# Row maxima of the first head group moved ahead of the attention stage, a new order of the projection stage, and biases added by TensorE

## The chip, the cores and the metric

The kernel runs on all 8 cores of one Trainium2 chip. Each core has two batches of its own (OWN = 2) and the first 16 rows of all 16 batches. The metric is the device time in microseconds of the slowest core; lower is better.

## The reference

Two layers on x of shape 16 x 1024 x 256. Cut to what matters:

```
xn = layernorm(x)
x  = x + L0_attn(xn) + xn @ (W + up_aux @ (lora_up @ (lora_down @ down_aux))).T + b
xn = layernorm(x)
# L1_attn: 16 heads of 16, ALiBi bias, causal, softmax
q = xn @ q_w + q_b;  k, v = split(xn @ kv_w + kv_b)
att = softmax(causal(q @ k.T / 4 + slope * (key - query)));  y = (att @ v) @ o_w + o_b
# L1_ffn: xr, xk mix each row with the row before it
r = sigmoid(xr @ W_r.T);  kk = relu(xk @ W_k.T) ** 2;  f = r * (kk @ W_v.T)
x = x + y + f
```

L0_attn works across the 16 heads of the same token in up to three rounds, each of which makes new queries, keys and values with small 16 x 16 products, and stops when the mean change is small. The kernel runs its rounds on the first 16 rows of all batches.

## The kernel before

Two programs follow each other on every core, with a handover between them: `prepare` (called the front here) and `attend` (the back).

The front does three things at once. (1) The rounds of L0_attn on the early rows, a long chain of small steps (`cen`, `var`, `root`, `dev`, `norm`, `qbd`, `qkp`, `scp`, `sub`, `exp`, `pt`, `pbd`, `pvp`, `op`, `ai`). The inverse root of the variance is made by three Newton steps on VectorE, but for the key side of rounds 1 and 2, where GpSimd makes it with one power instruction (line 1513). (2) Eight projection steps m = 0 to 7, each of 256 tokens, in the order `PLACES` = (batch 0, quarter 0), (1, 0), (0, 1), (0, 2), (0, 3), (1, 1), (1, 2), (1, 3). A step normalises x (`stats0`, `dev0`, `xn`), transposes it (`turn0`), multiplies it by the first layer's matrix (`f0`), adds the biases and x (`bias` on GpSimd, line 1524; `x1` on VectorE, line 1400), normalises and transposes again (`turn1`, `x1h`, `x1T`, `x1l`), and makes q, k, v and the three products of L1_ffn (`kk`, `r`, `kv`). Every product is three passes of fp32r matmuls with high and low parts: `by_token` and `by_dim` issue 12 matmuls of 256 columns for each. q and k are cut into three bf16 parts (`hi`, `re`, `mid`, `lo`), and stored to memory (`st`); v gets its bias on VectorE (`vb`, line 1435) and is stored (`vst`). (3) A short version of a step for the early rows once the rounds are over (names beginning with `m`), whose stores `mst` and `mrows` overwrite rows 0 to 15. When the five steps of batch 0 and `mst` of batch 0 are stored, q and k of head groups 0 and 1 of that batch are loaded back in the layout of the back (`keys` and `rests`; group 0 from SyncE's queue, group 1 from ScalarE's).

Which instruction stands where in each engine's program is decided ahead by `FrontPlan`: it takes for each operation a cost, what it depends on and a rank (100 per step, shifted by the table `SKEW`), and places, engine by engine, the ready operation of lowest rank. Each engine then runs that list in order. Projections share a ring of four PSUM banks; `RELEASE` names the step that frees a bank.

The back handles 8 groups (2 batches x 4 groups of 4 heads). For each group t: 19 units `max` (TensorE makes the masked products of the main parts in one of two banks of 1024 columns, VectorE reduces them to negated row maxima in `t_mxc`, line 2237); `join` (line 2244); GpSimd splits the maxima in three bf16 parts; TensorE turns them (`rows`), ScalarE copies them (`lift`, line 2182) and issues two DMAs that put them in extra rows of q (`spread`, line 2192). Only then can the `pair` products with the maxima subtracted run (TensorE, line 2110), followed by the exponentials on ScalarE (line 2173), masks on GpSimd, `weigh` with v (line 2126), and an output projection per batch. Here too the order is written ahead, by `plan`, which lets the maxima of later groups run beside the pairs of earlier ones; while no `rows` has been placed, it fills idle time of TensorE with matmuls on a constant (`warm`, line 2140).

Of the kernel before, what the change touches and what calls it, by code (L numbers as in the profile page):

```python
# [14 lines left out]
FP32 = mybir.dt.float32  # L15
# [22 lines left out]
GH = 4  # L38
# [98 lines left out]

NC = B * DC
# [10 lines left out]
def width(it):  # L149
# [3 lines left out]

FRONT_HOP = 60
FRONT_TAIL = {"PE": 178, "ACT": 131, "DVE": 100, "POOL": 70, "SP": 2200}
HOLD = 0.00
SKEW = {"stats0": 1037, "dev0": -573, "xn": 621, "turn0": -155, "xTh": -164, "xTl": 383, "f0": -508, "bias": 208,
        "x1": 1265, "stats1": -169, "x1n": 693, "turn1": -56, "x1h": -1361, "x1T": -818, "gap": -125, "v": -44,
        "vt": 1264, "lat": -1526, "pick": -338, "latp": -40, "vst": 2433, "cen": -1153, "mixl": 497, "root": 597,
        "const": 1407, "x1st": -44, "sqr": 654, "kv": 67, "fst": 309, "gate": -105, "marks": -878, "again": 717,  # L160
        "relu": 1984, "mix": -229, "var": -53, "re": 292, "ksl": -2255, "x": 628, "mid": 494, "st": 962,
        "vb": 414, "mixh": 101, "mrows": 1172, "rests": -158, "keys": 155, "sq": 498, "k": -56, "q": -319,
        "kk": -1513, "dif": 58, "whi": -509, "ffn": 221, "r": 35, "small": 473, "dev1": 53, "mst": -218,
        "hi": -1090, "sqf": -768, "wlo": -366, "more": 187, "x1l": 371, "lo": -504}


class FrontPlan:
# [9 lines left out]
    def order(self):  # L177
# [10 lines left out]
        free = {n: 0.0 for n in left}  # L188
        placed = {n: [] for n in left}
        ring = self.ring = []  # L190
        while any(left.values()):
# [4 lines left out]
            for engine, waiting in left.items():  # L196
# [8 lines left out]
                cost = self.ops[e[2]][1]  # L205
                soon = [s for s in waiting if begin < s[0] < begin + HOLD * cost and s[1] < e[1] - 50]
# [7 lines left out]
            left[engine] = [e for e in left[engine] if e[2] != key]  # L214
            if key[0] in IN_RING:
                ring.append(key)
# [12 lines left out]
def front_steps():  # L229
# [23 lines left out]
    op("POOL", 7500, -500, ("marks",), ("rows", "rstd"), ("tsc", 1))  # L253
    for n in range(2 * EARLY):
        op("POOL", 2200, -450 + n, ("gap", n), ("rows", "rstd"), ("tsc", 1))
# [8 lines left out]
    op("DVE", 700, 15, ("small",), ("in", "weights"))  # L264
    op("PE", 600, c(0, 0), ("rows", "turn"), ("rows", "norm"), ("in", "early"))
    op("DVE", 600, c(0, 2), ("rows", "xT"), ("rows", "turn"))
    op("PE", 1800, c(0, 1), ("first", 1), ("rows", "xT"))
    op("PE", 1800, c(0, 3), ("first", 0), ("rows", "xT"))
    op("PE", 1800, c(0, 5), ("first", 2), ("rows", "xT"), ("centre", 1))
# [48 lines left out]
    def attention(it):  # L318
# [26 lines left out]
        if full:  # L345
            op("DVE", dve(width(it + 1)), r + 4, ("cur", 0, it + 1), ("ai", it))
# [2095 lines left out]
```

## Time and profile before

| | |
|---|---|
| time before, median of 2 runs | 468.46 us (462.75 and 474.18) |
| the profiled execution | 457.88 us |
| its span on the slowest core, 7 | 456.1 us; the other cores 451.4 to 455.5 us |
| busy on core 7: TensorE, VectorE, ScalarE, GpSimd | 416.8, 348.3, 268.8, 197.1 us |
| front / back on core 7 | about 0 to 202 / 202 to 456 us |

The profile is of one execution. Busy time of an engine is the time in which its records show it at work; matmuls overlap in the pipeline, so one's shown duration is longer than the distance to the next. Times below are microseconds from the start of the span of core 7.

### The profile page before, as it was taken

How to read it: one execution, taken by the hardware profiler on the slowest of the kernel's cores; microseconds unless marked ns; L12 is line 12 of the kernel's file. 1: busy time of each engine (PE TensorE's matmuls, PEld its weight loads, DVE VectorE, ACT ScalarE, POOL GpSimd, SP SyncE). 2: the span in 40 equal slices, each digit the busy share in tenths (PEclk: the TensorE clock that was granted, in tenths of full speed). 3: DMA queues.
4: the chain of work that ended last, by engine and by line, in shares of the span. 5: the costliest groups of instructions: out<-in, count | busy, mean ns of one | idle time of the engine just before them, and what ended most of it. 6: DMA issues, size and time to landing. Idle time of an engine off the chain costs nothing.

```text
span 456.1 us, 9572 instructions; the slowest of 8 cores (451.4 to 456.1 us)
## 1 busy us (share of the span) xinstructions
PE 416.8 (91%) x3691; PEld 262.8 (58%) x3691; DVE 348.3 (76%) x646; ACT 268.8 (59%) x574; POOL 197.1 (43%) x304
## 2 busy tenths in 40 slices
PE   9967799799998997989969998999999999999995
PEld 9744698799887997963333433444343443463253
DVE  2496889999988854559968898999989999950212
ACT  1154576478555653740037686877778678858860
POOL 1195369545744612753001332773424221423770
PEclk9965768778887877999959999999999999999999
DMA  6901304232233339963860056241506000015111
GB/s 167 218 14 27 97 1 142 66 97 76 89 117 101 110 51 220 263 189 83 152 165 1 15 139 203 74 97 50 118 22 148 4 1 4 1 50 185 48 47 46
DMA packets 50318, 42.19 MB, mean 92 GB/s; under 512 B 10118, under 2 KB 42880, under 8 KB 50272
## 3 DMA queue, kind: packets, MB, share of 16 engines
q1 hardware_dynamic: 48420, 39.78, 33.0%
q10 hardware_dynamic: 1852, 1.80, 1.8%
q8 instruction: 29, 0.48, 0.4%
q14 instruction: 17, 0.14, 0.1%
HBM read 26.08 MB, written 15.01 MB: 90 GB/s over the span
## 4 chain that ended last, share of the span: by engine, by line
PE 47%; DVE 3%; ACT 2%; DMA 1%; issue 1%; ACTq 1%; POOL 0%; DVEq 0%
PE t_r L2110 15%; PE t_y L2126 14%; PE t_a L2060 9%; PE t_r L2140 3%; PE t_a L2090 3%; DVE t_mxc L2237 2%; ACT t_prob L2173 1%; PE t_a L2066 1%; DMA t_q<-t_mrows 1%; PE t_r L2135 1%; ACTq L2192 1%; DVE t_yT L2261 0%; DVE t_ysw L2250 0%; PE t_r L2076 0%; DVE t_o L2272 0%
## 5 line engine op out<-in xcount | busy, mean ns | idle before, releaser
L2173 ACT ACTIVATE t_prob<-t_r 128x512 f32<-128x512 f32 (+2 forms) x320 | 152.3, 563 | 55.8 <-PE t_r L2110 55.2
L2237 DVE TENSOR_REDUCE t_mxc<-t_a 128x2 f32<-128x1024 f32 (+3 forms) x152 | 169.7, 1159 | 16.5 <-PE t_a L2066 12.5
L2110 PE MATMUL t_r<-t_q,t_k 122*128 122x128 bf16 (+1 forms) x576 | 90.5, 280 | 6.0 <-DMA t_q<-t_mrows 2.9
L2325 POOL TENSOR_SCALAR_AFFINE_SELECT t_prob<-t_prob 128x512 f32<-128x512 f32 x64 | 40.3, 636 | 89.6 <-ACT t_prob L2173 89.6
L2126 PE MATMUL t_y<-t_prob,t_v 128*32 128x512 f32 (+3 forms) x768 | 77.0, 495 | 0.6 <-POOL t_prob L2325 0.5
L2110 PEld LDWEIGHTS t_r<-t_q,t_k 122*128 122x128 bf16 (+1 forms) x576 | 38.9, 99 | 57.9 <-ACT t_prob L2173 35.0
L2060 PE MATMUL t_a<-t_k,t_q 51*128 51x128 bf16 (+3 forms) x576 | 57.8, 277 | 4.2 <-DVE t_mxc L2237 2.1
L2060 PEld LDWEIGHTS t_a<-t_k,t_q 51*128 51x128 bf16 x576 | 21.3, 94 | 56.0 <-DVE t_mxc L2237 32.2
L2126 PEld LDWEIGHTS t_y<-t_prob,t_v 128*32 128x32 f32 x768 | 17.5, 108 | 21.5 <-issue 13.2
L799 PE MATMUL f_b<-f_x1s,f_w_hi 128*128 128x256 f32 x128 | 28.9, 326 | 0.0
L2250 DVE STREAM_TRANSPOSE t_ysw<-t_y 128x512 f32<-128x512 f32 x16 | 11.3, 709 | 21.2 <-PE t_y L2126 21.2
L1542 POOL TENSOR_TENSOR f_part<-f_rest,f_part 128x512 bf16<-128x512 f32 x16 | 19.4, 1218 | 17.7 <-ACT f_part L1102 17.7
L2066 PE MATMUL t_a<-t_markk,t_markq 64*128 64x128 bf16 x256 | 24.8, 219 | 0.0
L1537 POOL TENSOR_TENSOR f_mixs<-f_mix,f_mixs 128x512 fp32r<-128x512 f32 x16 | 20.5, 1290 | 9.3 <-ACT f_mixs L1084 9.3
L799 PEld LDWEIGHTS f_b<-f_x1s,f_w_hi 128*128 128x128 f32 x128 | 24.2, 235 | 0.3
L1519 POOL TENSOR_TENSOR f_rstd<-f_ve,f_neghalf 128x2 f32<-128x2 f32 x16 | 12.9, 805 | 22.6 <-DVE f_ve L1181 22.6
L2347 POOL TENSOR_TENSOR t_yn<-t_ysw,t_rec 128x256 f32<-128x256 f32 x16 | 10.0, 623 | 25.2 <-DVE t_rec L2254 25.2
L799 PE MATMUL f_b<-f_x1s,f_w_lo 128*128 128x256 f32 x64 | 20.3, 317 | 0.0
L792 PE MATMUL f_b<-f_w_hi,f_xT 128*128 128x256 f32 x64 | 17.0, 347 | 3.2 <-DVE f_xT L1392 3.2
L2182 ACT CAST t_mrows<-t_r 96x128 bf16<-96x128 f32 x8 | 2.1, 263 | 28.7 <-PE t_r L2076 28.5
L1097 ACT ACTIVATE f_part<-f_b,f_columns 128x256 bf16<-128x256 f32 x32 | 13.4, 470 | 7.7 <-PE f_b L799 7.6
L1531 POOL TENSOR_TENSOR f_dif<-f_x1T 128x512 f32<-128x512 f32 x8 | 10.4, 1302 | 17.4 <-ACT f_edge L1079 17.4
(277 smaller groups left out, 852.1 us busy)
## 6 DMA issues: line engine op xcount, KB each, us to landing
scr_q<-f_part SPq DMA_DIRECT2D x16, 192.0 KB, 2.6
scr_k<-f_part SPq DMA_DIRECT2D x16, 192.0 KB, 2.8
t_q<-scr_q SPq DMA_DIRECT2D x14, 192.0 KB, 4.9
t_k<-scr_k SPq DMA_DIRECT2D x14, 192.0 KB, 5.4
t_q<-scr_q SPq DMA_DIRECT2D x42, 64.0 KB
t_k<-scr_k SPq DMA_DIRECT2D x42, 64.0 KB
scr_values<-f_v SPq DMA_DIRECT2D x8, 272.0 KB, 2.8
t_v<-scr_values SPq DMA_DIRECT2D x8, 272.0 KB, 5.8
```

Source lines behind the costliest of these rows:

```text
L792: mm = pe.matmul(bk[:, t * D:(t + 1) * D], src_[y][:, k, t * P:(t + 1) * P], weight[z][:, k, :], start=(n == 0), stop=(n == len(TERMS) - 1))
L799: mm = pe.matmul(bk[:, c * size:(c + 1) * size], weight[z][:, k, c * P:(c + 1) * P], src_[y][:, k, 0:size], start=(n == 0), stop=(n == len ...
L1537: i = pool.tensor_tensor(mixs[1][:, j, :, :], mix[:, j, :, :], mixs[0][:, j, :, :].bitcast(FP32), ALU.subtract)
L1542: i = pool.tensor_tensor(part[:, slot_of(n, m), place(n, 2), :, :], rest[:, n, :, :], part[:, slot_of(n, m), place(n, 1), :, :], ALU.subtract)
L2060: mm = pe.matmul(bank[:, 512 * e + at + lo:512 * e + at + hi], q[z][main, head, i * P:(i + 1) * P], k[z][main, head, k0 + lo:k0 + hi], sta ...
L2066: mm = pe.matmul(bank[:, 512 * e + at + far:512 * e + at + w], q_mark[marks, :], k_mark[marks, :], start=False, stop=True)
L2090: mm = pe.matmul(abank[n % A_SLOTS][:, i * D:(i + 1) * D], y[:, f, q0:q0 + P], w[:, f, :], start=(k == 0), stop=(k == len(terms) - 1))
L2110: mm = pe.matmul(ring[n % RING_BANKS][:, at * w + lo:at * w + hi], k[z][0:depth, head, j * P:(j + 1) * P], q[z][0:depth, head, q0 + lo:q0 ...
L2126: mm = pe.matmul(ybank[32 * h:32 * h + 32, q0 - 512 * c:q0 - 512 * c + w], v[t % BUFS][:, (j * GH + h) * VW:(j * GH + h) * VW + 32], prob[ ...
L2173: nc.scalar.activation(prob[:, at % SLOTS, h0:h0 + m, 0:w], ring[n % RING_BANKS][:, 0:m * w].rearrange("p (h n) -> p h n", h=m), ACT.Exp). ...
L2237: V.tensor_reduce(out, data, AX.X, ALU.max, negate=True).then_inc(s_au, 1)
L2325: pool.affine_select(piece, piece, [[0, GH], [1, P]], ALU.is_ge, zero, base=0, channel_multiplier=-1).then_inc(s_mask, 1)
```

## The change

- The functions of the row maxima (`max_units`, `max_cost`) move ahead of the front, with two new ones, `max_matmuls` and `max_reduced`. The front gets for group 0 all 19 units as steps `mxp` (TensorE, in the PSUM banks `low` that the rounds used) and `mxr` (VectorE); `mxp` needs the `keys` loads of group 0 and the end of the `m` steps. `t_mxc` is kept from the front to the back and preset by GpSimd (`mxset`). The back's plan starts with these units done.
- SyncE's program of the back waits until group 0's maxima have been spread before it loads the keys of groups 2 and 3; the plan's landing times are other ones.
- GpSimd's `bias` is gone. The row of biases is made into a high and a low part (`brows`, some ten VectorE instructions, once), and `by_token` begins `f0` and `v` with one more matmul for each 128 tokens (four per step, 32 in all). `vb` has no sum left and becomes two ScalarE copies per step instead of four VectorE sums.
- `root` of the key side in rounds 1 and 2 goes from GpSimd to VectorE's Newton steps.
- `x1l` reads the transposed block from PSUM instead of `x1T`, and frees the bank of `turn1` in its place.
- New costs, `HOLD`, `SKEW` and a term for a port shared by VectorE and GpSimd in `FrontPlan`: a new order on every engine. A branch that would put filling matmuls in idle stretches of TensorE comes with it, and `FILL = 0.0` leaves it without effect.

```
+FRONT_UNITS = NU
+HOLD = 0.14
+FILL, MAX_RANK = 0.0, 700
+PORT = {"root", "wide", "qbd", "pbd", "cur", "tsc", "mix", ...}
...
+    for u in range(FRONT_UNITS):
+        op("PE", 0.4167 * width_ + 5 * more / 4 + 100, MAX_RANK + u, ("mxp", u), ("keys", 0, 0), ("keys", 1, 0), ("const", 0), ...
+           ("mrelu",), ("mgate",), ("mffn",), ("mvb",), ("mre", "k"), ("mre", "q"), *last_of(("mxr", u - 2)))
+        op("DVE", 65 + 2 * len(two) * sum(e[2] for e in pieces) * 1.042, MAX_RANK + u, ("mxr", u), ("mxp", u), ("mxset",))
...
-        op("DVE", dve(512), r(18), ("vb", m_), ("v", m_), ("v_ones",), *L(("vst", m_ - 2)))
+        op("ACT", 550, r(18), ("vb", m_), ("v", m_), ("v_ones",), *L(("vst", m_ - 2)))
...
-RELEASE = {"turn0": "xTl", "f0": "x1", "turn1": "x1T", "v": "vb", ...}
+RELEASE = {"turn0": "xTl", "f0": "x1", "turn1": "x1l", "v": "vb", ...}
...
+                    if row_ is not None:
+                        pe.matmul(bk[:, t * D:(t + 1) * D], which[:, :], row_[:, :], start=True, stop=False)
...
+                elif kind == "mxp":
+                    if m == 0:
+                        pe.wait_ge(s_main_in[0], 16 * MAIN_LOADS)
...
+                    if m > 1:
+                        after(pe, seen, ("mxr", m - 2))
+                    mm = max_matmuls(pe, low[m % 2], early_q[0], early_k[0], scr["t_markq"], scr["t_markk"], m)
...
+                elif kind == "mxr":
+                    after(dve, seen, ("mxp", m), ("mxset",))
+                    i = max_reduced(V, mxc[:, 0, :, :], low[m % 2], m)
...
+            sp.wait_ge(s_m[0], 32)
             for t in range(EARLY, BUFS):
```

## Rows read from the trace of the kernel before

**Rows 1.** The cores: span, mean granted TensorE clock.
```profile
core 3: 451.4 us, clock 0.949
core 7: 456.1 us, clock 0.895
```

**Rows 2.** Windows of core 7: stretch, length, busy PE, PEld, DVE, ACT, POOL; clock, DMA.
```profile
0.00:60.00 60.00, 47.67 (x299) 38.70 (x299) 39.10 (x131) 23.27 (x44) 26.84 (x92) 0.79 0.40 99
60.00:160.00 100.00, 92.68 (x766) 85.51 (x766) 91.41 (x248) 63.40 (x141) 60.90 (x54) 0.77 0.30 91
160.00:202.00 42.00, 36.35 (x258) 35.24 (x256) 22.34 (x62) 23.48 (x53) 16.97 (x16) 0.83 0.74 177
202.00:227.00 25.00, 24.27 (x212) 9.17 (x212) 24.05 (x24) 0.23 (x1) 8.34 (x12) 1.00 0.60 132
227.00:234.00 7.00, 2.65 (x28) 1.43 (x29) 4.76 (x6) 0.04 (x1) 0.00 (x0) 0.65 0.79 187
234.00:400.00 166.00, 164.19 (x1727) 67.68 (x1727) 152.37 (x161) 125.90 (x268) 60.28 (x100) 0.98 0.26 65
400.00:456.00 56.00, 49.00 (x413) 25.09 (x410) 14.29 (x19) 32.53 (x68) 23.83 (x30) 0.99 0.23 77
```

**Rows 3.** Timeline of VectorE (DVE) from the front's end: start, us, instruction, idle before.
```profile
200.71 0.69 DVE L1448 SCALAR_TENSOR_TENSOR f_ffn<-f_gate,f_b 128x512 f32<-128x512 f32 x1 [1.90 <-PE f_b L792]
202.27 0.17 DVE L2275 MEMSET t_mxc<- 128x128 f32 x1 [0.87 <-PEq L474]
203.12 21.65 DVE L2237 TENSOR_REDUCE t_mxc<-t_a 128x8 f32<-128x1024 f32 x20 [0.68 <-PE t_a L2066]
224.68 0.18 DVE L2244 TENSOR_TENSOR t_mx<-t_mxc 128x32 f32<-128x32 f32 x1
224.78 6.99 DVE L2237 TENSOR_REDUCE t_mxc<-t_a 128x4 f32<-128x1024 f32 x7
235.51 1.23 DVE L2237 TENSOR_REDUCE t_mxc<-t_a 128x2 f32<-128x1024 f32 x1 [3.75 <-PE t_a L2066]
```

**Rows 4.** The chain that ended last, around the first pairs: start, us, what.
```profile
227.96 5.29 DMA t_q<-t_mrows
233.38 1.44 PE t_r L2110 x6
```

**Rows 5.** Waits from 160 to 203: who waited for whom, us, times, longest.
```profile
DVE f_ffn L1448 <- ACT f_gate L1120: 4.9, 1, 4.9
PEld f_b L792 <- DVE f_xT L1392: 3.4, 1, 3.4
```

**Rows 6.** Timelines of ScalarE's and SyncE's DMA queues: start, us, line, what is issued.
```profile
167.86 0.36 ACTq L129 DMA_DIRECT2D t_q<-scr_q  x1
...
175.24 0.47 SPq L113 DMA_DIRECT2D t_q<-in_q_pos  x1
...
180.79 1.35 SPq L118 DMA_DIRECT2D t_k<-scr_k  x3
```

**Rows 7.** The page's DMA issues: count, KB, median us to landing.
```profile
t_k<-scr_k SPq DMA_DIRECT2D x14, 192.0 KB, 5.4
scr_q<-m_part SPq DMA_DIRECT2D x4, 12.0 KB, 2.3
```

**Rows 8.** Groups of instructions, 0 to 202: count, busy us, mean ns, idle before.
```profile
L1435 DVE TENSOR_TENSOR f_v<-f_b,f_vbias 128x128 f32<-128x128 f32 x32 | 7.0, 279 | 2.5 <-PE f_b L792 2.5
L1097 ACT ACTIVATE f_part<-f_b,f_columns 128x256 bf16<-128x256 f32 x32 | 13.4, 470 | 7.7 <-PE f_b L799 7.6
```

**Rows 9.** The bias line on GpSimd: duration in ns, min/median/max.
```profile
L1524 POOL TENSOR_TENSOR f_x<-f_x,f_bias x8: 1272/1289/3466, 43.5 to 153.2; 128x512 f32<-128x512 f32 x8
```

**Rows 10.** Window, instructions of tile c_root alone: busy DVE, POOL; clock, DMA.
```profile
0.00:202.00 202.00, 12.27 (x34) 7.24 (x2) 0.79 0.42 111
```

**Rows 11.** Window, instructions of tile t_a alone: busy PE, PEld, DVE; clock, DMA.
```profile
202.00:224.70 22.70, 9.15 (x132) 4.47 (x132) 21.59 (x20) 1.00 0.59 137
```

**Rows 12.** Timeline of TensorE, matmuls of 256 columns at two moments: start, us shown.
```profile
178.02 0.41 PE L792 MATMUL f_b<-f_w_lo,f_xT 128*128 128x256 f32 x1
...
178.66 0.41 PE L792 MATMUL f_b<-f_w_lo,f_xT 128*128 128x256 f32 x1
...
191.39 0.28 PE L799 MATMUL f_b<-f_x1s,f_w_lo 128*128 128x256 f32 x1
...
191.75 0.28 PE L799 MATMUL f_b<-f_x1s,f_w_lo 128*128 128x256 f32 x1
```

More of the change, by code:

```diff
@@ new lines, with max_cost @@
+MAX_UNITS = max_units()
+NU = len(MAX_UNITS)
+GROUPS = NG * OWN
+PAIRS = [(r, range(h, h + n)) for r in range(NQ) for n in (1 + (KEY_QUADS[r][3] <= 256),) for h in range(0, GH, n)]
+NPAIR = len(PAIRS)
+FIRST_PAIR = [min(x for x, p in enumerate(PAIRS) if p[0] == r) for r in range(NQ)] + [NPAIR]
+DIAGONAL = [r for r, (j, c, q0, w) in enumerate(KEY_QUADS) if q0 == j * P]
+LAST_QUAD = [QT // 2 - 1, NQ - 1]
+def max_cost(u):
+    pieces, two = MAX_UNITS[u]
+    width = sum(w + P * near for i, k0, w, near in pieces) * len(two)
+    return width, 4 * len(two) * sum(1 + near for i, k0, w, near in pieces)
@@ L205, in order @@
                 cost = self.ops[e[2]][1]
+                if (engine == "POOL" or engine == "DVE" and e[2][0] in PORT) and port > begin:
+                    begin = port
                 soon = [s for s in waiting if begin < s[0] < begin + HOLD * cost and s[1] < e[1] - 50]
@@ L214, in order @@
             left[engine] = [e for e in left[engine] if e[2] != key]
+            if engine == "POOL" or engine == "DVE" and key[0] in PORT:
+                port = begin + self.ops[key][1]
+            idle = begin - free[engine]
+            if FILL and engine == "PE" and placed["PE"] and idle > 700 and len(ring) < len(IN_RING) * STEPS:
+                if len(ring) < PROJECT_BANKS or opens < free["PE"] + 200:
+                    placed["PE"].append(("fill", len(ring), min(24, int(FILL * (idle - 300) / 220))))
             if key[0] in IN_RING:
@@ L456, in front_steps @@
     return fp
-RELEASE = {"turn0": "xTl", "f0": "x1", "turn1": "x1T", "v": "vb", "kk": "relu", "r": "gate", "kv": "ffn"}
+RELEASE = {"turn0": "xTl", "f0": "x1", "turn1": "x1l", "v": "vb", "kk": "relu", "r": "gate", "kv": "ffn"}
 def released(key):
@@ L829, in _ @@
                 kind, m = key[0], key[-1]
+                if kind == "fill":
+                    at, count = key[1:]
+                    nxt = in_ring[at]
+                    if nxt in before_in_ring:
+                        after(pe, seen, released(before_in_ring[nxt]))
+                    elif bank_of[nxt] is high[3]:
+                        after(pe, seen, ("lora", 5))
+                    for _ in range(count):
+                        mm = pe.matmul(bank_of[nxt][:, 0:P], ones[:, :], ones[:, :], start=True, stop=True)
+                    mm.then_inc(s_pe, 1)
+                    continue
                 if kind in IN_RING:
@@ L1393, in _ @@
                 elif kind == "x1":
-                    after(dve, seen, ("f0", m), ("bias", m))
+                    after(dve, seen, ("f0", m), ("dev0", m))
+                    if m < 2:
+                        after(dve, seen, *[("wlo", i) for i in range(1, len(PRODUCTS))])
                     if m > 1:
@@ L1665, in stream @@
         return self.now
[L1669 to L1676 removed]
+FIRST_LOAD, SECOND_LOAD, FIRST_VALUES, RESIDUAL_LOAD = 0, 9000, 5000, 13000
 def plan(watch=None):
@@ L1782, in plan @@
     rank = 0
+    for u in range(FRONT_UNITS):
+        pl.done["max", 0, u] = 0.0
+    maxima_in(0)
     def cost(kind, x):
```

339 lines of the change are left out of this document (174 added, 165 removed).

## The prediction

> **What bounds the kernel now.** I read the cores first: they end within 5 us of each other, at nearly one clock [rows 1], so one core's account serves, and I take core 7, which sets the time. The windows come next [rows 2]. From 60 to 160, VectorE is busy 91.4 of 100 us and TensorE 92.7, at a granted clock of 0.77: the body of the front has two engines near their limit. From 160 to 202 VectorE falls to 22.3 of 42 us. From 202 to 227 it is VectorE alone: one run of 20 row-maximum reductions takes 21.65 us with no gap, starting 0.85 us after its first instruction of the back, and the join of group 0 follows at 224.68 [rows 3]. TensorE shows 24.3 of 25 us there, but only 9.15 us of it belong to the maxima [rows 11]; the rest is the warm filler. After the join comes a pure wait: the chain has the 12 KB DMA of the split maxima landing for 5.29 us, and the first pair product starts at 233.38 [rows 4], 8.70 us after the join. From 234 to 400 TensorE is full (164.2 of 166 us) and VectorE close (152.4) [rows 2]; the tail is shorter on both. So 31 us, from 202.3 to 233.4, go by before the steady stage starts, and about 22 of them are work that VectorE could only do earlier where it is idle.
>
> **The back.** The change takes 19 of the 20 reductions out of that run: 19/20 of 21.65 is 20.6 us. The join can then stand where VectorE's first instruction stands now, at 202.27, in place of 224.68: 22.4 us [rows 3]. The 8.7 us from join to first pair stay, as nothing in split, turn, lift and DMA changes. SyncE now holds the key loads of groups 2 and 3 back until that DMA has landed, so it could go quicker: a 12 KB store took 2.3 us [rows 7], which would give 3 us; two loads of values still go ahead of it. I take none of the 3 and keep them for the range. Against it, the lead on group 1: before 233.4 eight of its reductions are done (one of the 20, and seven more [rows 3]); after, about 8 us hold seven. One reduction more in the full stage costs 1.1 us. The keys of group 2 start 9 us later against the handover; the loads of one group take some 11 us of issue and land 5.4 us later [rows 7], about when group 1's maxima run out. Lower end 0, upper 4 us; I take 0.5, since the pair products of group 0 still fill TensorE then. Back: 22.4 - 1.1 - 0.5 = 20.8 us saved, from 18 to 25.
>
> The warm filler goes with the maxima it filled. The row shows that it did not carry over anyway: the clock is 1.00 through it and 0.65 from 227 to 234, while TensorE stands behind the maxima's DMA [rows 2]; the first pairs already begin throttled. So I price its loss at 0, at most 3 us (some 6 us at the lower level, 1.2 GHz, beyond what is paid now). The Trainium skill ("TensorE: Matmul & The Clock Gate", section "What's actually happening") says that throttled is the default state and activity releases it, which speaks against taking filler away; by it the same 6 us at half rate would cost 3, and by the row above nothing.
>
> **The front, on VectorE.** Its ledger to 202 is 39.1 + 91.4 + 22.3 = 152.8 us busy [rows 2], so 49.2 idle: 20.9 before 60, 8.6 to 160, 19.7 after. The change adds the maxima, 20.6. It adds two roots: what touches `c_root` on VectorE takes 12.3 us for four roots, copies that stay included [rows 10], so 3.1 each at most and about 2 at least: 5 for the two (4 to 6). The bias rows are some ten instructions at about 0.28 us, from the 128x128 sums [rows 8]: 2.5 (1.5 to 4). It removes `vb`, 7.0 [rows 8]. Sum: 152.8 + 20.6 + 5 + 2.5 - 7.0 = 173.9 us. If the idle time before 160 stays (29.5) and of the 19.7 behind it 6 remain as latency between the last steps, the front ends at 173.9 + 29.5 + 6 = 209.4, 7.4 us later than 202. Ends: if the new order also takes 6 us out of the earlier idle time, growth is 1; if 14 of the last 19.7 remain, it is 15.
>
> **The same on TensorE.** 32 more matmuls of 256 columns. Three of them take 0.64 us at 178 and 0.36 us at 191 [rows 12]: 0.213 and 0.12 each, so 3.8 to 6.8 us, twelve of them after 160. The maxima bring at most 9.15 [rows 11]. TensorE's busy time after 160 becomes 36.4 + 9.2 + 1.4 = 47 us, an end no sooner than 207: near VectorE's, below it, so VectorE's decides.
>
> **Edits at nothing.** ScalarE gets 16 copies at about 0.47 us [rows 8], 7.5 us; it is busy 63 of 100 us [rows 2], and they are work of a free engine. That cover is gone while its queue issues loads: from 167.86 [rows 6] it leaves VectorE waiting 4.9 us and TensorE 3.4 [rows 5]; this wait is there already. `x1l` from PSUM is the same 512 columns as `xTl`; it holds a bank some 0.7 us longer, in a ring of four. `bias` takes 8 x 1.29 us from GpSimd [rows 9], which had 61 of 100 us and is no bound [rows 2]. One bias ran 3.47 us instead of 1.29 [rows 9]: something made it wait. The Trainium skill ("SBUF — State Buffer", section "Who interferes with whom") says that a VectorE instruction with two SBUF inputs contends with a GpSimd instruction that reads SBUF; by it the eight fewer readers could give VectorE back some 2 us, and the row alone gives none. The branch for fillers has no effect.
>
> **The sum.** 20.8 - 7.4 = 13.4 us saved: 457.9 becomes 444.5, 2.9% less. The timed runs before are 462.75 and 474.18, median 468.46, so their quicker one lies 1.1% above the profiled execution and the median 2.3%. I put the forecast between the profiled scale and that: 444.5 x 1.006 = 447 us.
>
> **The rivals.**
> (a) The new order pays in itself: its costs and its term for the shared port fit the chip better, the early-row rounds finish sooner, and the 19.7 idle us after 160 take all the maxima. For: VectorE waits 4.9 us for one gate and TensorE 3.4 for one transpose there [rows 5], single waits of a bad placement. Growth 0 or less: 457.9 - 21 to 25 = 433 to 437. Chance 0.20.
> (b) The keys of group 0 come too late. They are loaded by SyncE's queue behind `rests` and `mrows`: issued from 175.24 to 182.1 [rows 6], landed about 5.4 later [rows 7], 187. With the same landing, VectorE has 20.6 us of maxima and some 7 of the last steps still to do: the front ends at 215, growth 13, 2 more for imperfect packing; gain 5 to 8: 450 to 453, no change to be told. For: the rank of `keys` is still behind that of `rests`; against: the plan has the maxima on its path now, which it hadn't. Chance 0.25.
> (c) Slower. TensorE runs its list in order, and the first `mxp` waits for those keys. If the plan, which believes in a landing 2.2 us after issue, puts it before most of the last three steps, their products stand behind a blocked engine until 187, and 33 us of them come after, with 7 to 9 of maxima: 229, growth 27, no gain (459). It decides from a block of 20 us on; each us beyond is lost; at 9 more it is past 2%: 468. For: ScalarE's and SyncE's queues are late against such a belief already; against: the step order leaves much work ranked before it. Chance 0.10.
> (d) The forecast itself, growth 3 to 11, 440 to 449 in the profiled scale: 0.45.
>
> **The numbers.** A measurement of this kernel can tell about 2%, 9.2 us, from no change. (a) and (d) lie beyond it, (b) within, (c) half within: faster 0.65, same 0.28, slower 0.07. The range takes in (a) and (b) and the scale from the profiled run to the median: 433 less 1 to 453 x 1.023 = 463, 432 to 463; what is left out is most of (c).
>
> **What the profile after should show.** The reductions run of 20 is gone from the first 25 us of the back, and first pairs start about 8.7 us after a join that is among VectorE's first instructions there. Front end at 205 to 213. VectorE's busy share after 160 at 85% or more. The steady stage unchanged in length: from first pair to end 222 to 225 us (456.1 - 233.4 = 222.7). I am wrong if TensorE shows a wait of over 5 us before its first maximum; if the front grows by over 12 us; or if the stage behind the first pair grows because the keys of group 2 are late.

## The result: 1.0% slower, and the profile after

The changed kernel takes 466.15 us (median of 27 runs, 463.93 to 479.59) against 463.40 for the kernel before in runs on the same chips (26 runs, 458.35 to 475.96). The ratio is 1.0101, 95% interval 1.0077 to 1.0125: slower by a small amount that is clear of noise, though less than the 2% below which the prediction speaks of no change, and 19 us above the forecast of 447. In one experiment below (`FRONT_UNITS = 0` set in the fastest version) some cores ran at a lower granted clock in every execution, so its undisturbed cores are read instead of its ratio.

The cores first; they lie close together again, and core 2 sets the time.

```profile
core 0: 459.0 us, clock 0.922
...
core 2: 464.7 us, clock 0.909
...
core 7: 463.0 us, clock 0.913
```

The windows of core 2, to be laid beside [rows 2] (columns as there). From 160 to 202 VectorE has 23.20 us of work, hardly more than the 22.34 of before, though most of the 21 us of maxima were to lie there; TensorE has 29.01 of 42 and its granted clock is 0.76. What was moved in did not fill the hole.

```profile
0.00:60.00 60.00, 44.13 (x304) 35.53 (x308) 37.81 (x135) 20.68 (x37) 18.98 (x84) 0.83 0.36 90
60.00:160.00 100.00, 89.08 (x798) 81.55 (x791) 87.96 (x260) 67.87 (x160) 43.27 (x52) 0.92 0.31 91
160.00:202.00 42.00, 29.01 (x240) 25.21 (x238) 23.20 (x39) 17.11 (x37) 11.86 (x12) 0.76 0.66 138
202.00:227.00 25.00, 18.35 (x156) 14.53 (x154) 19.00 (x25) 8.79 (x20) 12.79 (x9) 0.93 0.40 123
227.00:234.00 7.00, 3.99 (x39) 2.23 (x39) 3.82 (x4) 0.55 (x2) 1.42 (x9) 0.50 0.02 6
234.00:400.00 166.00, 158.96 (x1652) 65.28 (x1651) 146.63 (x154) 117.87 (x252) 56.86 (x95) 0.96 0.40 87
```

Where the time went is seen best in three segments of one core: to the join of group 0; from it to the first exponential; from there to the end. The rows of the join and of the first exponential on core 2, two from before and two from after:

```profile
220.91 0.18 DVE L2244 TENSOR_TENSOR t_mx<-t_mxc 128x32 f32<-128x32 f32 x1
229.69 1.58 ACT L2173 ACTIVATE t_prob<-t_r 128x512 f32<-128x512 f32 x3 [6.44 <-PE t_r L2110]
...
220.01 0.19 DVE L2317 TENSOR_TENSOR t_mx<-t_mxc 128x32 f32<-128x32 f32 x1 [0.33 <-PEq L574]
233.71 2.14 ACT L2259 ACTIVATE t_prob<-t_r 128x512 f32<-128x512 f32 x4 [4.35 <-PE t_r L2196]
```

So the segments of core 2 were 220.9, 8.8 and 225.3 us before (span 455.0) and are 220.0, 13.7 and 231.0 after (464.7). The join is 0.9 us sooner, not 15; the two segments behind it grew by 4.9 and 5.7. Core 2 is the extreme in the first of them: over all eight cores the join is 3.7 us sooner in the mean (223.3 to 219.6), and the two segments behind it grew by 5.1 and 6.4. Each of the three has a wait of its own.

**A, in front of the join.** SyncE's queue, in order of time: it issues the rest rows of group 0 (line 129: the rows of the operands that only the pair products need) from 159.58 and its keys (line 118: the main rows of q and k, 768 KB) until 170.01.

```profile
159.58 1.80 SPq L129 DMA_DIRECT2D t_q<-scr_q  x1
...
163.28 1.43 SPq L118 DMA_DIRECT2D t_q<-scr_q  x3
...
168.58 1.43 SPq L118 DMA_DIRECT2D t_k<-scr_k  x3
...
171.88 4.56 SPq L812 DMA_DIRECT2D scr_k<-f_part  x2
176.48 4.13 SPq L839 DMA_DIRECT2D scr_res<-f_x  x1
```

TensorE's timeline at the first maximum, which waits for them:

```profile
181.87 0.29 PE L188 MATMUL f_c<-t_k,t_q 51*128 51x128 bf16 x2 [10.67 <-DMA t_k<-scr_k]
```

The waits from 160 to 240 (us in total, times, longest):

```profile
DVE t_mxc L212 <- PE f_c L193: 13.2, 2, 12.9
...
PE f_c L188 <- DMA t_k<-scr_k: 10.7, 1, 10.7
```

TensorE stands for 10.67 us and VectorE for 12.9, with the projections of the last steps queued behind the blocked engine. The keys landed 11.9 us after their last issue; on cores 0, 5 and 7 it was 11.8 to 13.0, with waits of TensorE of 10.1 to 11.5. The DMA issues of over 4 us at 171.88 and 176.48 I read as a full queue (two stores of the same kind took 1.34 us together at 154.97). The windows of the DMA (last three columns: clock, DMA share, GB/s) show a share above 1 from 164 on.

```profile
160.00:164.00 4.00, 3.98 (x34) 3.74 (x33) 3.47 (x8) 2.19 (x5) 0.28 (x2) 1.00 0.85 201
164.00:168.00 4.00, 4.00 (x35) 3.81 (x33) 1.38 (x2) 3.18 (x7) 3.47 (x3) 1.00 1.07 185
168.00:172.00 4.00, 3.10 (x25) 2.88 (x24) 1.93 (x7) 0.00 (x0) 1.31 (x2) 1.00 1.10 142
172.00:176.00 4.00, 0.00 (x0) 0.00 (x0) 0.00 (x0) 2.69 (x5) 0.89 (x2) 0.94 1.09 220
176.00:180.00 4.00, 0.00 (x0) 0.00 (x0) 0.00 (x0) 0.00 (x0) 0.00 (x0) 0.50 1.08 186
```

**B, behind the join.** VectorE's timeline (answering to [rows 3]) and GpSimd's. The run of 20 is gone, as it should be; the join stands at 220.01. But GpSimd begins its part, the split, only at 227.57: four memsets that zero the gaps of later operand buffers are ahead of it in its program, and it may start them only when the front is over. Before, the 22 us of maxima hid them.

```profile
216.72 0.69 DVE L1589 SCALAR_TENSOR_TENSOR f_ffn<-f_gate,f_b 128x512 f32<-128x512 f32 x1 [0.45 <-PE f_b L898]
217.33 2.35 DVE L212 TENSOR_REDUCE t_mxc<-f_c 128x2 f32<-128x1024 f32 x2
220.01 0.19 DVE L2317 TENSOR_TENSOR t_mx<-t_mxc 128x32 f32<-128x32 f32 x1 [0.33 <-PEq L574]
...
229.85 3.82 DVE L212 TENSOR_REDUCE t_mxc<-t_a 128x4 f32<-128x1024 f32 x4 [6.26 <-PE t_a L193]
```

```profile
219.97 1.80 POOL L2374 MEMSET t_q<- 32x2048 f32 x1 [7.22 <-POOLq L574]
221.82 1.80 POOL L2374 MEMSET t_k<- 32x2048 f32 x1
223.68 1.80 POOL L2374 MEMSET t_q<- 32x2048 f32 x1
225.53 1.80 POOL L2374 MEMSET t_k<- 32x2048 f32 x1
227.38 0.25 POOL L2377 MEMSET t_v<- 128x15 f32 x4
227.57 0.20 POOL L2406 CAST t_mpart<-t_mx 128x32 bf16<-128x32 f32 x1
```

**C, behind the first pair.** The chain that ended last, to be laid beside [rows 4]. The DMA of the maxima now lands in 2.27 us instead of 5.29, as nothing stands before it. Then the chain goes into SyncE's queue: the loads of groups 2 and 3 were held behind that DMA, and start at 232.71, where they started between 202 and 206 before on the four cores that I read (the last row is that of core 2 before).

```profile
229.39 0.87 ACTq L2278
230.30 2.27 DMA t_q<-t_mrows
232.66 0.04 issue
232.71 0.30 SPq L93
...
202.14 0.30 SPq L93 DMA_DIRECT2D t_q<-in_bmask  x1
```

They are issued until 257. The join of group 2 comes at 285.46, against 274.41 on the same core before.

### The profile page after: what moved, and what is told of

Same layout as the page of the kernel before. It is cut to its first block, busy times and chain, and to the rows that moved or that the text cites. A ratio compares the mean times of both kernels' runs of the same rounds, so it can differ in the third digit from the quotient of the medians.

```text
span 464.7 us, 9535 instructions; the slowest of 8 cores (459.0 to 464.7 us)
## 1 busy us (share of the span) xinstructions
PE 401.0 (86%) x3667; PEld 252.7 (54%) x3667; DVE 341.0 (73%) x641; ACT 272.9 (59%) x590; POOL 172.6 (37%) x295
## 4 chain that ended last, share of the span: by engine, by line
PE 37%; DVE 3%; SPq 3%; ACT 2%; POOL 2%; issue 2%; DMA 2%; ACTq 1%; POOLq 0%
PE t_y L2212 13%; PE t_r L2196 13%; PE t_a L188 6%; PE t_a L2176 3%; ACT t_prob L2259 2%; DVE t_mxc L212 2%; DMA t_k<-in_k_one 1%; SPq L118 1%; PE t_a L193 1%; PE t_r L2221 1%; POOL t_k L2374 1%; POOL t_q L2374 1%; ACTq L2278 1%; DMA t_q<-t_mrows 0%; SPq L98 0%
## 5 line engine op out<-in xcount | busy, mean ns | idle before, releaser
L212 DVE TENSOR_REDUCE t_mxc<-t_a 128x2 f32<-128x1024 f32 (+3 forms) x133 | 149.4, 1158 | 27.2 <-PE t_a L193 22.2
L188 PE MATMUL t_a<-t_k,t_q 51*128 51x128 bf16 (+3 forms) x504 | 51.9, 286 | 5.5 <-PEq L574 2.9
L188 PEld LDWEIGHTS t_a<-t_k,t_q 51*128 51x128 bf16 x504 | 19.2, 97 | 51.2 <-DVE t_mxc L212 25.6
L212 DVE TENSOR_REDUCE t_mxc<-f_c 128x2 f32<-128x1024 f32 (+3 forms) x19 | 21.4, 1162 | 13.4 <-PE f_c L193 13.2
L1662 POOL TENSOR_TENSOR f_rstd<-f_ve,f_neghalf 128x2 f32<-128x2 f32 x16 | 11.8, 736 | 46.4 <-DVE f_ve L1314 41.3
L905 PE MATMUL f_b<-f_x1s,f_w_hi 128*128 128x256 f32 x128 | 25.0, 294 | 0.2 <-DVE f_x1s L1561 0.2
L193 PE MATMUL t_a<-t_markk,t_markq 64*128 64x128 bf16 x224 | 23.0, 230 | 0.0
L905 PEld LDWEIGHTS f_b<-f_x1s,f_w_hi 128*128 128x128 f32 x128 | 20.7, 199 | 1.3 <-DVE f_x1s L1561 1.0
L188 PE MATMUL f_c<-t_k,t_q 51*128 51x128 bf16 (+3 forms) x72 | 8.7, 334 | 12.6 <-DMA t_k<-scr_k 10.7
L1669 POOL TENSOR_TENSOR f_dif<-f_x1T 128x512 f32<-128x512 f32 x8 | 8.3, 1042 | 27.8 <-ACT f_edge L1205 27.8
L905 PE MATMUL f_b<-f_x1s,f_w_lo 128*128 128x256 f32 x64 | 18.4, 288 | 0.0
```

Source lines behind the costliest of these rows:

```text
L188: mm = pe.matmul(bank[:, 512 * e + at + lo:512 * e + at + hi], q[main, head, i * P:(i + 1) * P], k[main, head, k0 + lo:k0 + hi], start=Tru ...
L193: mm = pe.matmul(bank[:, 512 * e + at + far:512 * e + at + w], q_mark[marks, :], k_mark[marks, :], start=False, stop=True)
L212: return V.tensor_reduce(out, data, AX.X, ALU.max, negate=True)
L905: mm = pe.matmul(bk[:, c * size:(c + 1) * size], weight[z][:, k, c * P:(c + 1) * P], src_[y][:, k, 0:size], start=(n == 0), stop=(n == len ...
```

## Experiments

All ratios are against the kernel before, run on the same chip beside them, with 95% intervals; all segments are core 2's (to the join, join to first exponential, from there to the end), to be read against 220.9, 8.8, 225.3 before and 220.0, 13.7, 231.0 after. One core of one execution can stand a few microseconds off, the join above all, so here are the means over the eight cores of each profiled execution. The last column tells how long before the first exponential SyncE issues the first load of group 2.

| version | last feed-forward step | join | join to first exponential | from there to the end | loads of group 2 ahead by |
|---|---|---|---|---|---|
| before | 199.3 | 223.3 | 8.6 | 222.6 | 27.3 |
| after | 216.3 | 219.6 | 13.7 | 229.0 | 1.0 |
| no hold | 217.4 | 220.7 | 14.2 | 223.1 | 10.5 |
| landing of 12 us in the plan | 204.4 | 214.5 | 13.6 | 227.6 | 1.0 |
| memsets behind the split | 215.4 | 218.6 | 7.9 | 227.9 | 1.0 |
| keys first | 203.3 | 207.7 | 13.4 | 228.3 | 0.7 |
| three edits, landing of 12 us | 203.8 | 213.9 | 8.0 | 227.4 | 2.8 |
| three edits, keys first (the fast version) | 204.0 | 208.4 | 7.7 | 226.8 | 2.5 |
| after, no maxima in the front, no hold | 202.8 | 226.7 | 10.4 | 222.3 | 29.0 |
| fast version, no maxima in the front (cores 0 to 3) | 200.6 | 224.9 | 6.3 | 229.3 | 1.1 |
| old order, maxima moved, landing of 12 us | 201.3 | 219.3 | 7.7 | 227.2 | 2.5 |
| old order, maxima moved, keys first | 200.4 | 215.0 | 7.7 | 227.8 | 2.5 |
| fast version with fillers | 201.9 | 206.3 | 7.5 | 228.7 | 2.3 |

### Each wait by itself

Wait C, the hold:

```diff
-            sp.wait_ge(s_m[0], 32)
             for t in range(EARLY, BUFS):
```

> The changed kernel without SyncE's wait for the spread of group 0's maxima: the keys of groups 2 and 3 are loaded as soon as the gaps are zeroed. Theory of three waits: the loads issue some 10 us sooner, the spread of group 0 lands 2 to 3 us later beside them, the wait of the first pairs of group 1 (4.3 us in the changed kernel) goes, and so does VectorE's 5 us wait after it; the end is 2 to 6 us sooner, ratio 0.998 to 1.006. Rival: held loads are hidden, as the maxima of group 1 last until they have landed; then the later spread decides and the end is 0 to 3 us later, ratio 1.010 to 1.017.

Measured: 1.0018 (0.9984 to 1.0051); segments 220.1, 14.1, 222.0. The last segment is back, the other two are hardly changed (0.1 and 0.4 us). The hold cost about 0.8%.

Wait A, by telling the planner that keys land 12 us after their issue, so that it puts the maxima later:

```diff
-... ("keys", e, t), ... tail=2200)
+... ("keys", e, t), ... tail=12000)
```

> The changed kernel with one number changed in the front's plan: the keys of groups 0 and 1 are taken to land 12 us after their issue instead of 2.2, as the trace of the changed kernel has it (issued to 170.0, landed 181.9), so TensorE's list has more projection work ahead of the first maximum. Theory of three waits: TensorE's wait of 10.7 us before its first maximum shrinks to under 3 us and the front ends 5 to 9 us sooner than at 219.7; ratio to the kernel before 0.992 to 1.002. Theory of VectorE's surplus: the maxima only move behind the projections, VectorE idles less in the wait and has more to do after it, and the front ends within 2 us of 219.7; ratio 1.007 to 1.013.

Measured: 1.0058 (1.0021 to 1.0095); segments 215.5, 13.7, 228.3. The wait is gone (first maximum at 186.1, without one) and the last step's feed-forward ends 11 us sooner, at 205.4 against 216.7; but the join is only 4.5 us sooner. From 205 to 215 VectorE works off maxima that were now too late to fill anything. The wait was turned into a run. The ratio lies between the ranges of the two theories, and its interval meets that of the changed kernel; the joins, 5.1 us sooner in the mean of eight cores, are the clearer sign of a gain.

Wait B, the memsets behind the split:

```diff
+            def gaps():
...
                 elif what == "split":
                     split(t)
+                    if t == 0:
+                        pool.wait_ge(s_mp, SPLITS)
+                        gaps()
```

> The changed kernel with one edit: GpSimd zeroes the gaps of the later operand buffers (four memsets of 1.8 us and more, seen at 220 to 227.4 us) behind the split of group 0's maxima instead of ahead of it. Theory, that these memsets lengthened the step from the join of group 0 to the first pair product from 8.7 to 12.7 us and that this step sets the start of the steady stage: join to first pair 8 to 9 us, TensorE's wait on GpSimd's part of the maxima under 1.5 us instead of 5.5, and 4 us of the end saved: ratio to the kernel before 1.001 (0.998 to 1.004) instead of 1.010. Rival, that the key loads of group 2, which still start only behind the maxima's DMA, set the end: the first pair comes 4 us sooner but the join of group 2 only 4 us sooner too if the hold follows the DMA, so the same 4 us; if the joins of groups 2 and 3 stay where they are, ratio 1.008 to 1.010.

Measured: 0.9964 (0.9934 to 0.9994), below what the theory gave; segments 218.3, 8.1, 227.5. Of core 2's gain 1.7 us lie in front of the join, where the edit does nothing that I can name; the mean of eight cores moved by 1.0 there, and by 1.1 the other way in the run without the hold, whose edit stands behind the join too, so this is scatter. The 5.8 us between the join and the first exponential are the edit's. The last segment shrank as well, by 3.5 us on core 2 and 1.1 in the mean; the held loads start sooner, at 225.39 instead of 232.71.

```profile
223.50 1.81 POOL t_q L2375
225.39 0.30 SPq L93
```

The load of group 2 no longer waits for the DMA but for its own gap to be zeroed, and it starts only 1.0 us ahead of the first exponential, as in the changed kernel. So this edit has a price of its own, which comes out below.

Wait A again, at its root: the keys of group 0 issued ahead of the rest rows, group 1's behind, landing taken as 6 us.

```diff
-            op(LOADER[t], 3300, 700 + 2 * t + e, ("keys", e, t), ... tail=2200)
-            op(LOADER[t], 900, 710 + 2 * t + e, ("rests", e, t), ...
+            op(LOADER[t], 3300, (-1500 if t == 0 else 900) + 2 * t + e, ("keys", e, t), ... tail=6000)
+            op(LOADER[t], 900, (710 if t == 0 else 2400) + 2 * t + e, ("rests", e, t), ...
```

> The changed kernel with only the order of the key loads edited (group 0's first, plan's landing 6 us); the hold of the later loads and GpSimd's memsets ahead of the split stay. Theory, that the three waits add: the combined version went from 1.010 to 0.972; of its 0.038 the memsets alone gave 0.014 and the hold alone 0.008, which leaves 0.016 for the keys: ratio 0.994 (0.990 to 0.998), TensorE without a wait of over 4 us before its first maximum, last front step at 202 to 206. Rival, that the early front is worth nothing while the memsets and the hold stand behind it: GpSimd starts its memsets 12 us sooner too and the loads follow the join, so the gain passes through in full; if it does not, ratio 1.005 or more.

Measured: 0.9877 (0.9793 to 0.9960); segments 208.6, 13.5, 228.0. The join is 11.4 us sooner and all of it arrives at the end. This is below the range of my theory (0.990 to 0.998), though the interval, of four runs, reaches into it; the rival, that the gain would be lost behind it, fell. The three single gains (0.0224, 0.0083 and 0.0137) add up to 0.044, and the three edits together gave 0.038 (below); the intervals are too wide to tell these apart.

### All three together

The three edits with the later maxima (landing of 12 us):

> The changed kernel, its new order kept, with three edits together: the memsets behind the split, the key loads of groups 2 and 3 no longer held back on SyncE, and the front's plan taking the keys of group 0 to land 12 us after their issue instead of 2.2. Theory, that three waits, each on the path, ate the gain and that they add: alone the second gave 0.008 and the third 0.004 against the changed kernel, the first should give 0.009, so 1.010 - 0.021 = 0.989 (0.985 to 0.993), with first pair at 222 to 226 us and first pair to end 222 to 225 us. Rival, that they cover for one another (a stage behind them is late anyway, for instance the values or the keys of group 1): 0.996 or more, as in the better of the single ones.

Measured: 0.9869 (0.9805 to 0.9932); segments 215.3, 8.1, 224.9. By the single runs 0.0083, 0.0043 and 0.0137 should come off 1.0101, which gives 0.984, inside the interval: this agrees with three waits that add.

The three edits with the keys first:

> As the one with three edits, but the two queues are also told to issue the key loads of group 0 ahead of the rest rows, and group 1's loads later, and the plan takes a landing of 6 us. Theory that the 12 us of landing come from the loads of both groups standing on the queues together: the keys of group 0 land within 6 us of their issue, TensorE does its first maxima before 180 us, front's last step 2 to 4 us sooner than with three edits: 0.982 to 0.988. Rival, that the landing is long because of the stores ahead and not of the second group: landing stays near 10 us, TensorE waits again 4 us or more before its first maximum, and the ratio is 0.990 or more.

Measured: 0.9719 (0.9654 to 0.9784), 448.83 us; segments 208.7, 7.7, 225.9, span 442.3. The ratio is below the range of my theory. Two of its signs held, the first maxima before 180 us and the keys landed within 6 us; the third did not: the last step is no sooner in the mean of eight cores (204.0 for 203.8), it is the join that came 5.5 us sooner. The changed kernel with three things around the move set right is 2.8% faster than the kernel before. This is the fast version of what follows. SyncE's queue in it, answering to that under A:

```profile
160.67 1.86 SPq L118 DMA_DIRECT2D t_q<-scr_q  x3
...
165.68 1.36 SPq L118 DMA_DIRECT2D t_k<-scr_k  x3
...
167.68 0.35 SPq L129 DMA_DIRECT2D t_q<-scr_q  x1
```

TensorE's first maximum:

```profile
170.32 0.23 PE L188 MATMUL f_c<-t_k,t_q 51*128 51x128 bf16 x2
```

The windows of the DMA:

```profile
160.00:164.00 4.00, 4.00 (x36) 3.94 (x35) 4.00 (x10) 3.63 (x9) 2.76 (x4) 1.00 0.51 145
164.00:168.00 4.00, 3.88 (x34) 3.70 (x33) 1.31 (x3) 1.31 (x4) 1.89 (x2) 1.00 0.67 181
168.00:172.00 4.00, 3.30 (x49) 2.99 (x47) 2.00 (x8) 1.10 (x2) 0.00 (x0) 1.00 1.07 239
```

The keys' last issue is only 3.0 us sooner (167.04 against 170.01), but TensorE's first maximum is 11.5 us sooner, 3.3 us behind that issue instead of 11.9. The row shows no wait, so the landing took at most that; on core 5 TensorE waited 0.80 us, until 3.7 us behind the last issue. My theory for this run, the loads of both groups on the queues together, names the cause only in part: ScalarE's queue issues the keys of group 1 from 164.4 to 170.8 in this version too. What changed is that the 1.5 MB of rest rows (eight loads of 192 KB, four of each group) no longer stand ahead. The DMA share from 160 to 168 is 0.51 and 0.67 instead of 0.85 and 1.07, and it is above 1 only from 168 on.

And the hole is filled: from 160 to 202 VectorE has 34.32 us of work against 23.20.

```profile
160.00:202.00 42.00, 38.20 (x341) 34.21 (x339) 34.32 (x57) 25.97 (x56) 18.69 (x18) 0.96 0.69 178
```

The price of the memsets behind the split stands in the last two columns of the table. In the three versions whose loads of group 2 start 10 us or more ahead of the first exponential, the last segment takes 222.3 to 223.1 us; in the ten that start them 0.7 to 2.8 us ahead, by the hold or by the gaps zeroed late, it takes 226.8 to 229.3. The fast version is among these ten: with its memsets behind the split the loads wait for the gaps (213.87 on core 2, 5.2 us after the join; before they started 18.8 us ahead of it), so it still pays some 4 us of wait C. On core 2 alone (225.9 against 225.3) this does not show. That the late loads are the cause is shown for the hold, by the run without it, and argued for the memsets; a version that zeroes the gaps before the join and has no hold was not run with the keys first.

### What the move is worth, and what the new order

The changed kernel with no maxima in the front, and no hold (all else of the change in place):

```diff
-FRONT_UNITS = NU
+FRONT_UNITS = 0
-            sp.wait_ge(s_m[0], 32)
```

> The changed kernel with none of group 0's maxima in the front (all 19 units in the back, as in the kernel before) and without SyncE's added wait: what is left of the change is the new order, the bias rows on TensorE, the v copies on ScalarE and the roots on VectorE. If these parts pay in themselves, the front ends at 192 to 199 instead of 201.4 and the ratio to the kernel before is 0.985 to 0.996. If they cost, the front ends at 203 or later, the ratio is above 1.004, and a part of the loss isn't the maxima's at all.

Measured: 1.0095 (1.0063 to 1.0127); segments 227.8, 10.4, 223.4. So the new order with the bias rows and the roots was dearer by itself, about 4 us on the last feed-forward step (202.0 to 204.7 over four cores read, against 196.9 to 201.1), although VectorE has 10 us less to do up to there on core 2 (143.7 for 153.4). Without the maxima the front's end is thus not set by the amount of VectorE's work; what does set it was not taken apart. Against it the fast version, at 0.9719, puts the worth of the move at 0.038, some 17 us, memsets and key order included.

The same question asked of the fast version:

> The fastest version (0.972) with the one edit that no maxima of group 0 stand in the front: all 19 go back behind it. What the move itself is worth once nothing waits. Theory by the prediction's ledger, 13 us or 0.029: ratio 1.001 (0.997 to 1.007), join 12 to 16 us later than there. Rival, that the gain of that version is mostly the three mended waits and hardly the move: ratio 0.990 or less.

Measured: 1.0343 (1.0273 to 1.0413), which is not read, for the reason given with the result. Segments 224.5, 6.2, 228.4, span 459.1, against 442.3 with the maxima in the front: the join moved by 15.8 us, the span by 16.8. The rival, that the move is hardly worth anything, falls by these alone. But 16.8 is not the worth of the move by itself: with the maxima behind the front the memsets behind the split hold the loads of group 2 back to 229.65, where they start at 209.10 in the run above, and the last segment is 229.3 against 222.3. The undisturbed cores end at 459.1 to 462.2, later than the same cores before (451.4 to 455.0), so as far as the spans of two executions tell, the range of my theory (0.997 to 1.007) is not borne out either.

The opposite corner: the kernel before with its own order, costs, biases, value bias and roots, only the maxima moved, and the three edits. First with the landing of 12 us, then with the keys first:

> The kernel before with its own order, plan costs, bias tiles, value bias and roots on GpSimd, and only the maxima of group 0 moved into the front, with the landing of 12 us in the plan, no hold of the loads and the memsets behind the split. Theory, that the new order and the parts that came with it cost about 4 us by themselves (the run without maxima in the front had its last front step at 203.9 against 200.7): last front step near 205 to 210, first pair at 219 to 223, ratio 0.980 (0.975 to 0.986), lower than with three edits in the new order. Rival, that the new order is what makes room for the maxima in the front: here the front grows by 12 us or more, and the ratio is 0.990 or more, no better than three edits in the new order.

Measured: 0.9987 (0.9946 to 1.0028); segments 219.0, 7.7, 225.5.

> The kernel with the old order and only the maxima moved (0.9987 [0.9946, 1.0028] with the landing of 12 us), now with the keys of group 0 issued ahead of the rest rows and a landing of 6 us in its plan, as in the version that gave 0.972 in the new order. Theory, that what the old order lacked was keys early enough (its plan put 16 of the 19 reductions behind the last step): maxima spread between the last steps, first pair at 218 to 222 us, ratio 0.980 to 0.990. Rival, that the new order itself makes the room (value bias off VectorE's ledger, less of GpSimd's beside it, VectorE busier between 160 and 202): ratio 0.993 or more.

Measured: 0.9883 (0.9843 to 0.9922); segments 211.8, 7.8, 227.7. In the new order the same two pairs of settings gave 0.9869 and 0.9719. So the order that cost 0.009 without maxima in the front earns 0.012 to 0.016 with them. The table shows how: in the old order the last feed-forward step comes 2.5 to 3.6 us sooner than in the new one, but the join 5.4 to 6.6 us later, as most of the maxima stand behind the last step. Both of my theories were half right. The keys matter in the old order too (0.010 of gain), and the new order still makes room: VectorE's busy time to the end of the front is 154.1 us before and 166.6 in the fast version, 12.5 more although 21.4 of maxima came in. So the rest of the change took 9 us out. `vb` is 7.0 of that, and 3.3 more come from the instructions on `c_root`, which got faster (see below); the rows of biases went in. Which part of the order does what was not taken apart further.

### The filler

```diff
-FILL, MAX_RANK = 0.0, 700
+FILL, MAX_RANK = 1.0, 700
```

> The fastest version (0.972) with the filler matmuls of the plan switched on: 78 matmuls of 128 columns in eleven idle stretches among the first 40 steps of TensorE's list. Theory of the prediction, that fillers are worth nothing: ratio the same within 0.004, granted clock from 0 to 160 us up by at most 0.03. Rival, that the lower granted clock of the front (0.80 in the first 60 us) is what fillers lift: clock up by 0.05 or more, last front step 2 us or more sooner, ratio 0.967 or less. A third outcome, that they delay the work behind them: 0.976 or more.

Measured: 0.9692 (0.9613 to 0.9772), 0.0027 below the fast version; the intervals overlap nearly wholly. The windows of core 2 from 0 to 160:

```profile
0.00:60.00 60.00, 55.63 (x426) 49.35 (x426) 35.95 (x126) 20.34 (x36) 17.34 (x83) 0.97 0.41 91
60.00:160.00 100.00, 87.56 (x836) 80.43 (x836) 91.47 (x272) 69.28 (x164) 44.11 (x54) 0.97 0.32 92
```

The clock rose from 0.80 and 0.91 to 0.97 in both, more than the theory of no effect allowed, and the last feed-forward step came 2.2, 2.6, 0.1 and 6.1 us sooner on cores 0, 2, 5 and 7. The segments are 206.1, 6.9, 227.4: part of it is lost behind. By its signs on the clock and the last step this is the rival; by the time no outcome is shown, as the interval of the ratio holds the bounds of both. A gain of 1 to 2 us is likely and not shown.

## Why the prediction was wrong

**The front, on VectorE** is the step that failed most: the 6 us of idle time that I left for the latency between the last steps, which held no wait for the keys. The ledger was pessimistic: 173.9 us of work foretold, 165.4 found (core 2, to 219.7, where 154.1 had been before). The maxima were 21.4 for 20.6. But "two roots: 5" came out negative: what touches `c_root` on VectorE took 12.9 us before and 9.6 after, though it counts 48 instructions for 34. This term makes most of the ledger's miss of 8.5 us, and it came from a wrong reading of [rows 10]: the 12.3 us there are not the price of four roots. Among the 34 instructions before are, on each core, four to seven that took 1.0 to 1.5 us where others of the same shape take 0.2 to 0.4, and every one of them ran beside an instruction of GpSimd. After, no core has one. Three rows of core 2 before, then the same line over the whole front, before and after (nanoseconds: least, median, most):

```profile
83.30 1.29 POOL L1524 TENSOR_TENSOR f_x<-f_x,f_bias 128x512 f32<-128x512 f32 x1
83.41 1.23 DVE L1166 TENSOR_TENSOR f_newton<-c_root 128x32 f32<-128x32 f32 x1
84.55 1.26 POOL L1537 TENSOR_TENSOR f_mixs<-f_mix,f_mixs 128x512 fp32r<-128x512 f32 x1
...
L1166 DVE TENSOR_TENSOR f_newton<-c_root x12: 158/192/1304, 28.1 to 125.5; 128x32 f32<-128x32 f32 x9, 64x8 f32<-64x8 f32 x3
L1299 DVE TENSOR_TENSOR f_newton<-c_root x18: 157/192/199, 29.3 to 116.3; 128x32 f32<-128x32 f32 x12, 64x8 f32<-64x8 f32 x6
```

What failed was the idle time beside the ledger: 35.5 us assumed, 54.3 found. Behind 160 it is 20.0, where 6 were assumed, and 8.4 in the fast version, in which nothing waits for keys. The fast version has 41.8, and core 2 had 43.5 before. The 12.5 between 54.3 and 41.8 are the wait for keys (12.9). The front grew by 19.8 us on core 2 (last feed-forward step 196.9 to 216.7), by 14.5 on core 7 and by 17.0 in the mean, not 7.4.

That wait was rival (b) joined to rival (c), which I had priced apart. (b) had the keys landing at 187, with a loss of 13; they landed at 181.9. (c) had a block that decides from 20 us on; it was 10.7. What happened is the late keys of (b) with the blocked order of (c): a block of 11 us in which the last steps' projections stood too, for TensorE and VectorE both idle in it. That (b)'s front end of 215 is also core 7's last feed-forward step (215.2) is luck: its keys came 7 us sooner than (b) had them, and the work left behind them was more. I had taken the landing as 5.4 us from [rows 7], a median over the whole kernel, most of whose loads run in the steady stage with a DMA share of 0.26; at 160 to 202 [rows 2] has 0.74. The share stood in my own rows and was not used.

**The back.** "The 8.7 us from join to first pair stay, as nothing in split, turn, lift and DMA changes" is wrong: they became 12.7 on core 2, the slowest after. I asked what each instruction costs and not what its engine does before it. The profile of before has the memsets in GpSimd's 8.34 busy us between 202 and 227 [rows 2], and their cover was the very run that the change removed. The 3 us kept for a quicker DMA were real (2.27 for 5.29) and were eaten by this. With the memsets moved behind the split this step fell to 8.1, so they are shown as the cause.

**The held loads**, 0.5 us taken, 4 the upper end: the last segment grew by 6.4 us in the mean of eight cores, and 5.9 of it came back when the hold was taken out alone. The reason given, that the pairs of group 0 fill TensorE, fails in TensorE's timeline of after, where the pairs of group 1 come late themselves:

```profile
266.07 1.44 PE L2196 MATMUL t_r<-t_q,t_k 122*128 122x128 bf16 x6 [4.28 <-issue]
```

The DMA of group 1's maxima was issued at 257.65, just behind the last of the loads, into a DMA share of 1.05 and 1.06 from 258 to 266; that it landed late for their sake is my reading, as the profile names no releaser here. TensorE's maxima wait for the keys of group 2 on every core of the changed kernel (0.9 us on core 2, up to 4.5), and on none where the hold alone is gone. With the hold gone and the memsets moved as well, such waits are back on most cores (up to 2.4 us in the fast version), which speaks for the price of the late gaps.

**The warm filler at 0** held. The first pairs ran at a clock of 0.54 to 0.55 from 230 to 240 before, and at 0.50 to 0.58 from 233 to 241 after. The Trainium skill ("TensorE: Matmul & The Clock Gate", section "What's actually happening") says that throttled is the default state and activity releases it; the version with fillers agrees with it, 0.97 for 0.80 in the first 60 us.

**The same on TensorE**: its work did not set the front's end in the changed kernel, whose TensorE stood for 10.67 us before its first maximum. Rows of bias took 4.88 us for the 16 of `f_xrow` and 9.89 for all 32, above the 3.8 to 6.8 given.

**GpSimd's contention** was told as worth some 2 us by the Trainium skill's rule and nothing by the row. The groups of VectorE with two operands in SBUF did get quicker. `f_ksq` went from 847 to 714 ns and `f_mix` from 546 to 510 between the kernel before and the version without maxima in the front, 1.1 and 1.2 us over the front. GpSimd's busy time to the front's end fell from 105.2 to 79.2. By the rule of the Trainium skill ("SBUF — State Buffer", section "Who interferes with whom") that a VectorE instruction with two SBUF inputs contends with a GpSimd instruction that reads SBUF, the trace agrees: `f_newton<-c_root` above took 1.23 us beside a sum on GpSimd and 0.19 in the median. Which of the edits took the collisions away, the fewer instructions on GpSimd or the order, was not taken apart.

**The core that was read.** I called the clocks nearly one, but [rows 1] has 0.949 and 0.895, and in the front they lie wider apart: from 60 to 160 the granted clock is 0.77 on core 7 and 0.98 on core 2, with TensorE busy 92.7 and 81.9 of 100 us. That TensorE is near its limit there holds for cores 6 and 7 only.

**The forecast itself** was 13.4 us saved, or 2.9%; the version with the three edits saved 2.8%. On core 7 its join stands at 209.2 where 202.27 + 7.4 = 209.7 was worked out. That the move pays, and by this path, is right; that the figures agree so well is partly luck. Up to the join core 2 has 166.6 us of work and 41.8 idle in that version, against 173.9 and 35.5 in the sum: two errors of 7.3 and 6.3 us that cancel. In the changed kernel itself the sum missed three times over, in the mean of eight cores: the join 3.7 us sooner instead of 15.0, the step behind it 5.1 longer instead of 0, the rest 6.4 longer instead of 1.6.

## What to carry to other kernels

When a stretch of work is moved away, list for each engine and queue what ran under it and is not on the path today (here GpSimd's memsets, two groups of loads): it is on the path tomorrow. Putting such work later is not free either, if something else waits for it: the memsets behind the split hold back the next loads. When a load becomes something that a busy engine waits for, price its landing by the DMA share of that stretch and by the bytes issued ahead of it on the queues, not by the median of the kernel, and issue what is waited for first. An in-order engine turns one late load into a loss for all work queued behind it, so a slower plan that believes in late data can beat a tight one. Before a mean of a group of instructions is used as their price, look at its least and most: six of the 34 instructions on `c_root` took 7.2 of the 12.9 us, where others like them take 1.6. And an order is only good for the work it carries: the new one slows the kernel without the maxima (1.0095) and speeds it up with them (0.9869 against 0.9987).

## What the runs showed of the hardware

The landing of the same 768 KB of keys took 11.9 us behind 1.5 MB of other loads and at most 3.3 us ahead of them (3.7 on core 5), at 3 us difference of issue. A 12 KB DMA took 5.29 us while loads were in flight (DMA share 0.79) and 2.27 us on empty queues (0.02). Small VectorE instructions of 0.2 to 0.4 us took 1.0 to 1.5 us when one of GpSimd ran beside them, four to seven times per core before and never after. Filling matmuls in the first 60 us raised the granted clock there from 0.80 to 0.97 on core 2, while no gain of the whole kernel is shown (0.9719 to 0.9692, intervals that overlap).
